# Chunk loop of layer 0 rebuilt around two PSUM banks for the large products and one for the state

### What does this kernel compute?

```
xn = layernorm(x)
# layer 0 attention, per head, chunks of 128 tokens (16 chunks, 16 heads, 64 features)
qp = relu(q_ch @ proj);  kp = relu(k_ch @ proj)
aw = (qp @ kp.T) * causal_mask
out = (qp @ kv_state + aw @ v_ch) / (qp @ k_state + aw.sum(-1) + 1e-6)
kv_state = kv_state + kp.T @ v_ch;   k_state = k_state + kp.sum(0)
attn = out @ Wout.T + bout
# layer 0 ffn: tokens with one of the top 75% of scores get gelu(xn @ w_block), others keep xn
x = x + attn + ffn(xn)
# layer 1
xn = layernorm(x)
x = x + softmax_attention(xn, rel_emb) + moe(xn)   # moe routes by sigmoid(xn @ router_w.T), top 4 of 16
```

### What does the change do?

The state is kept in PSUM bank 3 over all chunks: the products of `kv` are accumulated there, 64 columns a head, and ACT copies it as a whole to one of two `kvbf` tiles. The sum over keys comes from reductions that DVE does before the loop (`ksall`), and GpSimd copies it into column 64 of the same tiles. Scores are computed in two groups of four pairs of heads, each masked by one DVE operation of 128x1024. `ffn` and `out` alternate in banks 4 and 5 by half. The router's product has the weights as its stationary side and gives 16x128 logits, which ACT copies and PE transposes. The inverse root comes from GpSimd's power; the normalized tile is written by ACT, and the bf16 copy of its transpose by GpSimd. The products of `v1` are woven into the loop's last steps and go over banks 0 to 3; `act_l0` now holds their evacuations. The weights of the first `kq` are loaded into free columns of `kpT`.

```diff
-    kv32 = fv(161, NP * 2 * VW)
-    kvbf = bv_(161 + 4.125, NP * 2 * VW)
-    awm = [bv_(167.25 + 1.5 * i, 768) for i in range(2)]
-    atok = [bv_(170.25 + 2 * i, C) for i in range(2)]
+    kvbf = [bv_(161 + 2.125 * i, NP * 2 * VW) for i in range(2)]
+    awm = [bv_(165.25 + 2 * i, 1024) for i in range(2)]
+    atok = [bv_(169.25 + 2 * i, C) for i in range(2)]
+    ksall = small(NT * NP).rearrange("p (t h) -> p t h", h=NP)
+    lgs = fv(173.75, 128)
...
+    wk00 = kpT[:, :, 1024:1152]
+    wq00 = kpT[:, :, 1152:1280]
...
                 e.wait_ge(p_v1, 32)
+                e.wait_ge(p_kq, 8)
...
+    def pool_l0(e):
+        def ax(t):
+            e.wait_ge(xt_ld[t % 3], 16 * (t // 3 + 1))
+            e.tensor_scalar(xt[t % 3], xt[t % 3], aP[:, t:t + 1], bP[:, t:t + 1], ALU.mult, ALU.add).then_inc(g_ax, 1)
+            e.wait_ge(g_ax, t + 1)
+            e.tensor_tensor(xt[t % 3], xt[t % 3], boutb, ALU.add).then_inc(g_c1, 1)
+
+        def kscol(t):
+            if t >= 2:
+                e.wait_ge(p_cx, 3 * (t - 2) + 3)
+            if t >= 3:
+                e.wait_ge(g_c1, min(t + 1, NT))
+                e.wait_ge(g_xb, 2 * (t - 3))
+                e.wait_ge(g_pw, t - 2)
+            elif t == 2:
+                e.wait_ge(g_c1, 2 + 1)
+            for h2 in range(2):
+                r = slice(h2 * 64, h2 * 64 + 64)
+                e.tensor_copy(kvbf[t % 2][r].rearrange("p (i h w) -> p i h w", h=2, w=VW)[:, :, h2, 64],
+                              ksall[r, t - 1, :]).then_inc(g_ks, 1)
+                e.wait_ge(g_ks, 2 * (t - 1) + h2 + 1)
+
+        def xb(t):
+            for hf in range(2):
+                e.wait_ge(a_xf, 2 * t + hf + 1)
+                if hf == 0:
+                    e.wait_ge(p_ff, 2 * t + 2)
+                e.tensor_copy(xnT[:, 4 * hf:4 * hf + 4, t * 128:(t + 1) * 128],
+                              x1Tf[hf].rearrange("p (c q) -> p c q", c=4)).then_inc(g_xb, 1)
+
+        def pw(t):
+            e.wait_ge(d_s1, t + 1)
+            e.tensor_tensor(r10, va1[:, 0:1], mh1, ALU.pow).then_inc(g_pw, 1)
+
+        e.wait_ge(p_f, 32)
+        e.wait_ge(p_qk, 64)
+        for b in range(2):
+            e.memset(kvbf[b], 0.0).then_inc(g_z, 1)
+        e.memset(mh1, -0.5).then_inc(g_z, 1)
+        e.wait_ge(g_z, 3)
+        e.wait_ge(d_ks, NT - 1)
+        kscol(1)
+        e.wait_ge(bt_ld, 32)
+        e.wait_ge(d_ab, 2)
+        ax(0)
+        for t in range(NT + 2):
+            if t + 1 < NT:
+                ax(t + 1)
+            if 1 <= t < NT - 1:
+                kscol(t + 1)
+            if 2 <= t:
+                xb(t - 2)
+            if 1 <= t <= NT:
+                pw(t - 1)
+            if t == 11:
+                e.wait_ge(p_kv, 10)
+                e.dma_start(out=wv1, in_=wv1_r).then_inc(wv1_ld, 16)
+            if t == 13:
+                e.wait_ge(p_kv, 12)
+                e.dma_start(out=wk00, in_=wk1_r[0]).then_inc(wk_ld[0], 16)
+                e.dma_start(out=wq00, in_=wq1_r[0]).then_inc(wq_ld[0], 16)
...
     def pe_l0(e):
-        own5 = [(a_pb, 1)]
-        own7 = [(a_qk, 64)]
-
-        def take(own, nxt):
-            e.wait_ge(*own[0])
-            own[0] = nxt
-
-        def aw(u):
-            t, (p0, n) = u // 3, GP[u % 3]
-            if u >= 2:
-                e.wait_ge(d_mk, u - 1)
-            for i in range(n):
+        def aw(t, g):
+            u = 2 * t + g
+            if u:
+                e.wait_ge(d_mk, u)
+            for i in range(4):
                 for h2 in range(2):
                     r = slice(h2 * 64, h2 * 64 + 64)
-                    k = e.matmul(bank(2 * (u % 2) + h2)[:, i * 128:(i + 1) * 128], kpT[r, p0 + i, t * 128:(t + 1) * 128],
-                                 qpT[r, p0 + i, t * 128:(t + 1) * 128], start=True, stop=True)
+                    k = e.matmul(bank(h2)[:, i * 128:(i + 1) * 128], kpT[r, 4 * g + i, t * 128:(t + 1) * 128],
+                                 qpT[r, 4 * g + i, t * 128:(t + 1) * 128], start=True, stop=True)
             k.then_inc(p_aw, 1)
...
+        def kv(t):
+            e.wait_ge(a_kn, t + 1)
+            if t:
+                e.wait_ge(a_kv, 2 * t)
+            for i in range(NP):
+                for h2 in range(2):
+                    hd = 2 * i + h2
+                    k = e.matmul(bank(3)[h2 * 64:h2 * 64 + 64, i * 64:(i + 1) * 64], kpn_r(t)[:, i, h2 * 64:h2 * 64 + 64],
+                                 v65[:, t, hd * VW:hd * VW + 64], start=(t == 0 and i == 0), stop=True, skip_group_check=True)
             k.then_inc(p_kv, 1)
...
         def ffn(t, hf):
-            take(own7, (a_g, 2 * t + hf + 1))
+            if t >= 2:
+                e.wait_ge(d_c3, 2 * (t - 2) + hf + 1)
+            if t == 1:
+                e.wait_ge(a_g, hf + 1)
             for ci in range(8):
-                k = e.matmul(bank(7), xnT[:, ci, t * 128:(t + 1) * 128], wblk[:, ci, hf * 512:(hf + 1) * 512],
+                k = e.matmul(bank(4 + hf), xnT[:, ci, t * 128:(t + 1) * 128], wblk[:, ci, hf * 512:(hf + 1) * 512],
                              start=(ci == 0), stop=(ci == 7))
             k.then_inc(p_ff, 1)
 
         def out(t, hf):
-            take(own7, (d_c3, 2 * t + hf + 1))
+            if t < NT - 1:
+                e.wait_ge(a_g, 2 * (t + 1) + hf + 1)
+            else:
+                e.wait_ge(d_c3, 2 * (t - 1) + hf + 1)
             if hf == 0:
                 e.wait_ge(a_at, t + 1)
             for ci in range(8):
-                k = e.matmul(bank(7), qpT[:, ci, t * 128:(t + 1) * 128], wout[:, ci, hf * 512:(hf + 1) * 512],
+                k = e.matmul(bank(4 + hf), qpT[:, ci, t * 128:(t + 1) * 128], wout[:, ci, hf * 512:(hf + 1) * 512],
                              start=(ci == 0), stop=(ci == 7))
             k.then_inc(p_o, 1)
...
         def lg(t):
-            take(own5, (d_lg, t + 1))
             e.wait_ge(a_xf, 2 * t + 2)
             for ci in range(8):
-                k = e.matmul(bank(5)[:, 0:16], x1Tf[ci // 4][:, (ci % 4) * 128:(ci % 4 + 1) * 128], rwf[:, ci * 16:(ci + 1) * 16],
+                k = e.matmul(bank(7)[0:16, 0:128], rwf[:, ci * 16:(ci + 1) * 16], x1Tf[ci // 4][:, (ci % 4) * 128:(ci % 4 + 1) * 128],
                              start=(ci == 0), stop=(ci == 7))
             k.then_inc(p_lg, 1)
+
+        def lgt(t):
+            e.wait_ge(a_lg, t + 1)
+            e.transpose(bank(7)[:, 0:16], lgs[0:16, 0:128], ident_f32[0:16, 0:16]).then_inc(p_lt, 1)
+
+        def v1u(n):
+            t, hf = n // 2, n % 2
+            if n == 0:
+                e.wait_ge(wv1_ld, 16)
+                e.wait_ge(d_mk, 2 * NT)
+                e.wait_ge(d_nm, 3 * NT)
+                e.wait_ge(a_kv, 2 * (NT - 1))
+            if n >= 4:
+                e.wait_ge(a_v1, n - 3)
...
         kpn(0)
-        aw(0)
-        for t in range(NT + 3):
-            live = t < NT
-            if live:
-                aw(3 * t + 1)
-                ffn(t, 0)
-                ctx(3 * t)
-                if t < NT - 1:
-                    kv(3 * t)
-                    kpn(t + 1)
-            if 3 <= t:
-                lg(t - 3)
-            if live:
-                aw(3 * t + 2)
-                ffn(t, 1)
-                ctx(3 * t + 1)
-                if t < NT - 1:
-                    kv(3 * t + 1)
-            if 1 <= t <= NT:
+        for t in range(NT):
+            ffn(t, 0)
+            if t >= 3:
+                lgt(t - 3)
+            if t:
                 att(t - 1)
-            if 2 <= t <= NT + 1:
+            aw(t, 0)
+            ffn(t, 1)
+            ctx(t, 0)
+            if t:
+                out(t - 1, 0)
+            aw(t, 1)
+            if t >= 2:
                 xtr(t - 2, 0)
+            if t:
+                out(t - 1, 1)
+            ctx(t, 1)
             if t < NT - 1:
-                aw(3 * t + 3)
-            if 1 <= t <= NT:
-                out(t - 1, 0)
-            if live:
-                ctx(3 * t + 2)
-                if t < NT - 1:
-                    kv(3 * t + 2)
-            if 2 <= t <= NT + 1:
+                kv(t)
+            if t >= 2:
                 xtr(t - 2, 1)
-            if 1 <= t <= NT:
-                out(t - 1, 1)
+            ctx(t, 2)
+            if t < NT - 1:
+                kpn(t + 1)
+            if t >= 2:
+                lg(t - 2)
+        v1u(0)
+        v1u(1)
+        lgt(NT - 3)
+        att(NT - 1)
+        v1u(2)
+        out(NT - 1, 0)
+        v1u(3)
+        xtr(NT - 2, 0)
+        out(NT - 1, 1)
+        v1u(4)
+        xtr(NT - 2, 1)
+        v1u(5)
+        lg(NT - 2)
+        for n in range(6, 12):
+            v1u(n)
+        lgt(NT - 2)
+        xtr(NT - 1, 0)
+        v1u(12)
+        xtr(NT - 1, 1)
+        v1u(13)
+        lg(NT - 1)
+        for n in range(14, 17):
+            v1u(n)
+        lgt(NT - 1)
+        for n in range(17, 32):
+            v1u(n)
...
-        e.wait_ge(wv1_ld, 16)
-        e.wait_ge(a_xb, 32)
-        e.wait_ge(d_c3, 32)
         e.wait_ge(d_lg, NT)
```

(257 more changed lines are left out.)

100 lines of the change are left out of this document (36 added, 64 removed).

### What does the profiler show before the change?

How to read it: one execution, slowest core, us unless ns; L and a number is a source line. 1 busy time by engine, 2 the same in 40 slices (tenths; PEclk the granted TensorE clock), 3 DMA queues, 4 the chain that set the end, 5 groups by cost and what they waited for, 6 DMA issues and landing times.

```text
span 2753.7 us, 31735 instructions; the slowest of 8 cores (2732.2 to 2753.7 us)
## 1 busy us (share of the span) xinstructions
PE 2182.3 (79%) x10626; PEld 937.3 (34%) x10626; DVE 1159.5 (42%) x2045; ACT 893.2 (32%) x1141; POOL 198.6 (7%) x181
## 2 busy tenths in 40 slices
PE   1699656565696888888888699999679769869889
PEld 0244333333441222222222144444334324324334
DVE  4570443444337666666666512213223213213223
ACT  1135333333334777777777511010110110100110
POOL 0000211111006000000000100000000000000000
PEclk9999887778797999999999899999889989989999
DMA  7125110113034201110000163110232132242233
GB/s 171 33 41 83 40 39 32 35 36 69 31 68 139 46 1 38 38 38 16 23 31 1 22 94 54 24 31 1 44 49 31 31 62 31 31 61 31 31 54 123
DMA packets 99355, 127.37 MB, mean 46 GB/s; under 512 B 21888, under 2 KB 71680, under 8 KB 99072
## 3 DMA queue, kind: packets, MB, share of 16 engines
q0 software_dynamic: 82192, 63.19, 15.9%
q1 hardware_dynamic: 17008, 62.16, 6.5%
HBM read 171.47 MB, written 17.05 MB: 68 GB/s over the span
## 4 chain that ended last, share of the span: by engine, by line
PE 65%; ACT 13%; issue 8%; DVE 8%; DMA 6%; POOL 1%; DVEq 0%; ACTq 0%; SPq 0%; POOLq 0%
PE ps L705 25%; PE ps L717 12%; ACT arena L866 10%; PE ps L632 5%; PE ps L425 4%; DMA arena<-up_w 4%; PE ps L534 3%; PE ps L525 3%; PE ps L621 3%; PE ps L402 2%; PE ps L607 2%; PE ps L655 2%; PE ps L551 2%; DVE arena L1178 2%; DVE arena L1147 1%
## 5 line engine op out<-in xcount | busy, mean ns | idle before, releaser
L705 PE MATMUL ps<-arena 128*128 128x512 bf16 x3072 | 692.1, 389 | 158.1 <-DMA arena<-up_w 144.0
L866 ACT ACTIVATE arena<-ps 128x1024 bf16<-128x1024 f32 x512 | 518.0, 1024 | 209.8 <-PE ps L621 196.0
L705 PEld LDWEIGHTS ps<-arena 128*128 128x128 bf16 x3072 | 306.1, 100 | 542.9 <-issue 198.6
L1178 DVE TENSOR_TENSOR arena<-arena 128x1024 bf16<-128x1024 bf16 x512 | 375.5, 740 | 235.9 <-ACT arena L866 234.9
L783 ACT ACTIVATE arena<-ps 128x512 bf16<-128x512 f32 x192 | 114.7, 597 | 991.0 <-PE ps L705 991.0
L632 PE MATMUL ps<-arena 128*65 128x512 bf16 x1024 | 331.0, 406 | 109.3 <-DVE arena L1147 58.9
L717 PE MATMUL ps<-arena 128*128 128x512 bf16 x1536 | 332.5, 379 | 0.0
L1202 DVE TENSOR_TENSOR arena<-arena,ps 128x512 bf16<-128x512 bf16 x128 | 88.0, 688 | 458.3 <-PE ps L705 458.3
L621 PE MATMUL ps<-arena 64*128 64x512 bf16 x1024 | 209.5, 406 | 11.4 <-DVE arena L1139 8.4
L1215 DVE TENSOR_TENSOR arena<-arena,ps 128x512 f32<-128x512 f32 x192 | 132.0, 688 | 197.4 <-PE ps L717 197.4
L717 PEld LDWEIGHTS ps<-arena 128*128 128x128 bf16 x1536 | 150.3, 98 | 181.2
(11 more groups left out here) (138 smaller groups left out, 1586.9 us busy)
## 6 DMA issues: line engine op xcount, KB each, us to landing
arena<-x SPq DMA_DIRECT2D x32, 512.0 KB, 4.0
arena<-erel_d SPq DMA_DIRECT2D x16, 992.0 KB, 8.9
x_d<-arena SPq DMA_DIRECT2D x16, 512.0 KB, 2.6
arena<-x_d SPq DMA_DIRECT2D x16, 512.0 KB, 13.9
arena<-cmb_d POOLq DMA_DIRECT2D x16, 512.0 KB, 5.1
arena<-gate_w POOLq DMA_DIRECT2D x16, 512.0 KB, 7.7
arena<-up_w POOLq DMA_DIRECT2D x16, 512.0 KB, 9.5
arena<-down_w POOLq DMA_DIRECT2D x16, 512.0 KB, 11.1
```

The lines of the kernel that those rows point to most:

```text
L705: m = e.matmul(bank(2 * (i % 3) + which), w[:, ci, (k % 2) * 128:(k % 2 + 1) * 128], xnT[:, ci, tb * 512:(tb + 1) * 512], start=(ci == 0), ...
L866: e.activation(attn[s % 4], ps[:, (s % 2) * 1024:(s % 2) * 1024 + 1024], AF.Exp).then_inc(a_ex, 1)
L1178: e.tensor_tensor(av_, av_, est[hp % 2][:, :, f0:f0 + 512], ALU.mult).then_inc(d_bm, 1)
```

### What were the times without the change?

| | us |
|---|---|
| time, median of 3 runs (lowest to highest) | 2759.53 (2759.28 to 2762.72) |
| span of the profiled execution, slowest core (all cores) | 2753.7 (2732.2 to 2753.7) |
| PE / DVE / ACT / POOL busy over the span | 2182.3 / 1159.5 / 893.2 / 198.6 |
| stretch 560 to 650 (inside the chunk loop), 90 long: PE / DVE / ACT / POOL busy | 53.93 / 35.38 / 31.07 / 11.54 |
| granted PE clock in that stretch, share of full speed | 0.79 |
| granted PE clock in the stretch 960 to 1000 (softmax attention) | 1.00 |
| stretch 489 to 672, 6 chunks: ACT table loads | 12, 1283 ns each |

### What did the forecast say?

The prediction took bank hand-overs to bound the old chunk loop and PE the new one. It summed 2759.5 - 165 (loop) + 35 (routing) + 15 (tail) + 10 (residual) = 2655 us, range 2612 to 2705.

### What happened to the run time?

The kernel now needs 6.2% less time.

| | before | after |
|---|---|---|
| median, us | 2761.1 | 2589.0 |
| ratio, 95% interval | | 0.9377 (0.9359 to 0.9396) |
| span of core 0 in the profiled execution | 2753.0 | 2587.3 |

Comparisons use undisturbed executions; one experiment (all banks in the old order) was profiled only in a disturbed one, so its time comes from its other runs, and its chunk length from a core on which the products still had their normal durations there.

A forecast was written before the change was run, and what follows sets the result against it.

The forecast's parts named there:

- Bank hand-overs pace the loop, PE does not: Old chunk loop, 29.8 us a chunk: hand-over of banks 5 and 7 sets the pace, each product waiting for the last's evacuation.
- A chunk will take 19.5 us: Chunk loop after the change: 16.5 us with no wait plus 3 us of waits, 312 us in all, gaining 165 us.
- the small products (scores, contexts, state, transposes): PE work in each chunk of the new loop, estimated at 7 us.
- Waits were put at 3 us: New chunk loop: 3 us a chunk allowed because the DVE and GpSimd chain is about as long as PE's work.
- The large products and the router's product: New chunk loop: four large products at 1.89 us and a router's product of about half of 3.56 us make 9.4 us.
- The change takes half of the router's product away: Chunk loop: the router's product falls to about half of its 3.56 us.
- The routing is laid bare and the tail adds to v1: 35 + 15 us: After the loop: PE stands about 35 us in kq during routing; the loop's tail woven into v1 adds 15 us.
- The residual's later load costs the attention 10 us: Attention: the residual loads after kq, 13.8 us later, so GpSimd's 43.7 us of additions push in, costing 10 us.
- The forecast total: Whole kernel: 2655 us after the change; 0.94 chance of being faster by over 0.2%.
- The way to end slower, GpSimd's queue,: Chunk loop: in-order GpSimd waits for tile loads, keeping chunks near 30 us, about 2805 us total; slower by over 0.2%: 0.05.

The follow-up runs named there:

- run 43: Not a run label: in the attention's first 80 us ACT had run 43 instructions in the kernel before, and ran 38 in the kernel after.

### Why the loop gained 206 us, and where the prediction was wrong

The main cause of the 172 us is that PE no longer stands waiting for the evacuation of shared PSUM banks. Three changes do this: large products over two banks, small products over two banks, and a state that DVE and ACT no longer carry three times a chunk. Put into the old kernel together, with its order, table loads and router left alone, they took 147 us off. The two-bank large products alone took 24 us and the PSUM state alone 40 us. The small products over two banks were not tried alone in the old kernel, so how much of the other 83 us is theirs and how much comes only from the three together is not shown. In the new kernel, one bank for the large products costs 20 us, one for the small ones 46 us, and table loads 31 us.

The gain of the loop has two parts: PE's idle time in it fell by 127 us (186.5 to 59.6), and its busy time by 79 us, since more of its products ran at full clock.

- *Bank hand-overs pace the loop, PE does not.* Right, with the weights left open. Over six chunks of the old kernel PE waited 12 us for the large products' bank 7 and 56 us for bank 5, which keys, attention output and router shared. With the wait for bank 7 alone gone, the kernel gained 24 us, about that wait's size. With the state's additions and casts alone gone, other waits came up: PE waited 25 us in such a stretch for the normalized tile.
- *A chunk will take 19.5 us.* This is the step that failed: in steady chunks it measured 15.2 to 15.3 us. The term that was mis-sized most is the small products (scores, contexts, state, transposes), put at 7 us by an estimate with no row behind it. By PE's busy time they take, as an estimate, about 4.1 us: 79.64 us in six chunks are 13.3 a chunk, less 7.3 us of large products and 1.9 us of the router's. The same subtraction on the old kernel, at clock 0.78, gives 4.2 us (109.55 us busy in six chunks, less 62.7 us of large products and 21.4 us of the router's), so the old trace could have priced them, and PE's clock is not what made the 7 us too large. Waits were put at 3 us; PE is idle 2.0 us a chunk. The large products and the router's product came out as priced, 9.2 us against 9.4 (with the 7 us that makes 16.4, not 16.5). Over sixteen chunks the steady chunk would be 68 us below the forecast; the loop ended only 41 us below it (gained 206 us, forecast 165), since one chunk stood 8 us longer and the first and last chunks were not steady ones.
- *The change takes half of the router's product away*, by making its weights the stationary side. The duration came true, but not by the stationary side. Before, the 16 records took 3.56 us; the old form takes 1.91 us at full clock and the new form 1.92, and with one bank for the small products the new form took 3.57 us in some chunks. The halving is the clock; the stationary side changed nothing that these durations show. Rows for both:

```profile
421.14 1.91 PE L570 MATMUL ps<-arena 128*128 128x16 f32 x16
```

  for the old form in the old kernel with all banks split, and after:

```profile
483.68 1.92 PE L615 MATMUL ps<-arena 128*16 128x128 f32 x16
```

- *The routing is laid bare and the tail adds to v1: 35 + 15 us.* Right: from v1's first product to the attention's first it takes 120.5 us instead of 72.6 us, 48 us more, of which PE waits 35.8 us in one piece. The other 12 us, for the loop's tail and the rest, were not taken apart.
- *The residual's later load costs the attention 10 us.* This step failed too, in sign: 718.1 us instead of 727.4 us. The additions did start 13 us later, and in the attention's first 80 us ACT ran 38 instructions where it had run 43, so that part of the step holds. After 120 us the rest ran faster: 445 instructions of ACT in 598.1 us at clock 0.98, before 444 in 607.4 us at 0.96. Why the granted clock was higher there no run isolates.
- *The forecast total* was 66 us too high: 41 us in the loop, 19 us in the attention, the other 6 us mostly between medians and the profiled executions.
- *The way to end slower, GpSimd's queue,* did not come about. It waited 40.5 us for tiles of x in six chunks, but DVE waited only 4.8 us for its power (548 ns each). Only once, at the load of v1's weights, did that queue turn into a stop, of 8 us.

What stays open: from all banks and the state in the old order (2615 us) to the kernel after (2589 us), the loop gives about another 65 us (an estimate: 16 chunks at 15.2 instead of 19.3 us) and the later stages take about 40 back (9 + 39 us, less 9 in the attention). Nor was the new order tried in the old kernel by itself. Order of work, larger groups of scores and moved copies share that with the power (31 us where it was undone alone), and were not separated.

### What carries over to other kernels?

Where several in-order queues hand over a few shared banks, list for one period every wait of the bounding engine and who releases it. The whole list is worth more than its best-known entry: here the large products' bank gave 24 us, and the banks and the state together 147. Run each part alone before calling the rest a joint effect; here one part is missing. Price the bounding engine's work from the trace: the large products, taken at the full clock that some of them already had, came out right, and the small ones, taken without a row, were off by 3 us a chunk where a subtraction of rows gives 4.2 us. And when work moves ahead in a queue, look at what used to run under it: here 36 us of routing lost its cover. Whether it can be covered again no run shows.

### What did the runs show of the hardware?

- Stops cost twice, by the time that PE stands and by its clock afterwards. PE's granted clock was 1.00 at 2.0 us of idle time a chunk and also at 2.5 us (large products through one bank), 0.92 at 3.6 us (table loads back, 346 to 440) and 0.90 at 3.7 us (one bank for the small products, 346 to 440), and 0.78 at 12 us in the kernel before. A group of eight large products behind such a stop took 3.44 us instead of 1.85, the router's product 3.57 instead of 1.92.
- A float32 product of 128 x 128 by 16 columns, eight times, takes 1.91 us at full clock and 3.56 us at half, and 128 x 16 by 128 columns takes 1.92 and 3.57 us: at these sizes it does not matter which side is stationary.
- GpSimd's power on 128 x 1 takes 548 ns, and the copy of 128 x 512 from float32 to bfloat16 612 ns.
